# A fused three-layer block: first loads and steps in another order, value products in four corners of the array, the last two experts added by one-hot products

### What is the reference?

```python
# 1024 tokens (16 sequences of 64), width 512, float32 throughout
x = x + cross_attention(layernorm(x), ctx)   # 16 heads of 32, causal, keys and values from ctx (width 128)
x = x + latent_attention(layernorm(x), ...)  # 20 heads, low-rank q (192) and kv (128), rope part 64, causal
h = layernorm(x)
# mixture of experts: 64 experts, top 6 of a softmax over the gate
scores = softmax(h @ gate_w.T); topk_w, topk_idx = top_k(scores, 6)
gx = h_padded[buf_tok]                            # the rows of each expert's tokens, 128 slots
g, u = split(einsum('ech,ehi->eci', gx, gate_up))
eo = einsum('eci,eih->ech', silu(g) * u, down) * buf_w[..., None]
routed = zeros.at[buf_tok].add(eo)                # every row added to its token
shared = silu(h @ sg.T) * (h @ su.T) @ sd.T
x = x + routed + shared
```

### What does the change do?

The loads come as x0, the context of the first tile alone, the key and value weights, and then the constants; the rest of the context is loaded after the first block of mw. The wait on the constants moves from the head of VectorE and TensorE to their first use. In `first_steps` M2 goes ahead of the first transposes, and M3 behind x2T. In `period` the second half is put in another order. The A products of sequence b=1 go to the other half of the partitions, so that the four combinations of weight rows and output columns follow one another, and each engine's copy becomes two. In the end expert 62 too is brought in by a one-hot product, chained with that of 63 in the same bank; the sums are loaded tile by tile, the even one first, and VectorE adds the two sums and then the bank.

```diff
     o = norm(0, "ln1") + job(0, "k", "v", "xT", "q") + norm(1, "ln1")
-    o += score(0, "a0") + both(0, "M0") + rest(0, "a0") + score(0, "a1") + both(0, "M1") + rest(0, "a1")
-    o += job(0, "Ta0") + both(0, "Aa0") + job(1, "xT", "k") + job(0, "Ta1") + both(0, "Aa1") + job(1, "v") + both(0, "M2")
-    o += job(0, "o") + norm(0, "ln2") + job(1, "q") + both(0, "M3") + job(0, "x2T", "a") + both(0, "M4") + job(0, "aT")
+    o += score(0, "a0") + both(0, "M0") + rest(0, "a0") + score(0, "a1") + both(0, "M1") + rest(0, "a1") + both(0, "M2")
+    o += job(0, "Ta0") + both(0, "Aa0") + job(1, "xT", "k") + job(0, "Ta1") + both(0, "Aa1") + job(1, "v")
+    o += job(0, "o") + norm(0, "ln2") + job(1, "q") + job(0, "x2T") + both(0, "M3") + job(0, "a") + both(0, "M4") + job(0, "aT")
     return o
...
         o += job(t + 1, "x2T")
-    o += job(t, "v2_2") + score(t, "b2") + both(t, "Ab0") + job(t, "Tb1") + rest(t, "b2")
-    if nxt:
-        o += job(t + 1, "a")
+    o += job(t, "v2_2") + score(t, "b2") + both(t, "Ab0")
+    if pre:
+        o += job(t + 2, "xT") + rest(t, "b2") + job(t + 2, "k") + job(t, "Tb1") + job(t + 1, "a") + both(t, "Ab1")
+        o += job(t + 2, "q") + job(t, "Tb2") + job(t + 1, "aT") + both(t, "Ab2")
+    elif nxt:
+        o += job(t, "g00") + rest(t, "b2") + job(t, "Tb1") + job(t + 1, "a") + both(t, "Ab1") + job(t, "g01", "Tb2") + job(t + 1, "aT")
+        o += both(t, "Ab2") + job(t, "g02")
     else:
-        o += job(t, "gl0")
-    o += both(t, "Ab1")
-    if pre:
-        o += job(t + 2, "xT", "k") + job(t, "Tb2") + job(t + 2, "q") + both(t, "Ab2") + job(t + 1, "aT")
-    elif nxt:
-        o += job(t, "g00", "Tb2", "g01") + job(t + 1, "aT") + both(t, "Ab2") + job(t, "g02")
-    else:
-        o += job(t, "u00", "Tb2", "gt0") + [("exps", 0, t)] + job(t, "u01") + both(t, "Ab2") + job(t, "u02") + [("top", 0, t)]
+        o += job(t, "gl0") + rest(t, "b2") + job(t, "Tb1", "u00") + both(t, "Ab1") + job(t, "gt0", "Tb2") + [("exps", 0, t)]
+        o += job(t, "u01") + both(t, "Ab2") + job(t, "u02") + [("top", 0, t)]
     o += job(t, "o2") + [("stat", "ln3", t)]
...
             return job_bank[NTH["job"][name, t] % JB]
+
+        def values(name, t, par, b):
+
+            m, half, q = pairs_of(name[1:3]), (par + b) % 2 * DV, slice(b * SQ, (b + 1) * SQ)
+            dst, of = (cT, slice(m.start // 2, m.stop // 2)) if name[1] == "a" else (c2T, slice(m.start, m.stop))
+            src = bank_of(name, t)[half:half + DV, 0:(of.stop - of.start) * P].rearrange("p (a t) -> p a t", t=P)
+            return dst[par * DV:(par + 1) * DV, of, q], src[:, :, q]

...
             for name, dst, src in (
-                    ("consts", cst[:], consts), ("x0", x_all[:, 0], xt[:, 0]), ("ctx", ctxT_all, ctxT), ("wkv", WkvT, wkvT),
+                    ("x0", x_all[:, 0], xt[:, 0]), ("ctx0", ctxT_all[:, 0:P], ctxT[:, 0:P]), ("wkv", WkvT, wkvT), ("consts", cst[:], consts),
                     ("wq", WqT, wqT.rearrange("(k p) n -> p k n", p=P)), ("x1", x_all[:, 1], xt[:, 1]),
-                    ("mw0", mw_all[:, 0], mw[0]), ("mw1", mw_all[:, 1], mw[1]),
+                    ("mw0", mw_all[:, 0], mw[0]), ("ctx", ctxT_all[:, P:TOK], ctxT[:, P:TOK]), ("mw1", mw_all[:, 1], mw[1]),
                     ("wout", WoutT, woutT.rearrange("(k p) n -> p k n", p=P)), ("mw2", mw_all[:, 2], mw[2]),
...

-            sp.wait_ge(added[1][0], 16 * (E // 2 - 1))
-            for h in range(2):
-                half = slice(h * NT // 2, (h + 1) * NT // 2)
-                sp.dma_start(odd_sums[:, half], sums[1][h * TOK // 2:(h + 1) * TOK // 2].rearrange("(t p) d -> p t d", p=P)
-                             ).then_inc(odd_loaded[h][0], 16)
-                sp.wait_ge(added[0][0], 16 * E // 2)
-                for t in range(h * NT // 2, (h + 1) * NT // 2):
-                    sp.dma_start(x_all[:, t], sums[0][t * P:(t + 1) * P]).then_inc(even_loaded[t][0], 16)
+            sp.wait_ge(added[0][0], 16 * (E // 2 - 1))
+            for t in range(NT):
+                sp.dma_start(x_all[:, t], sums[0][tokens(t)]).then_inc(even_loaded[t][0], 16)
+                if t == 1:
+                    sp.wait_ge(added[1][0], 16 * (E // 2 - 1))
+                for k in range(2) if t == 1 else range(t, t + 1) if t else ():
+                    sp.dma_start(odd_sums[:, k], sums[1][tokens(k)]).then_inc(odd_loaded[k][0], 16)
             for t in range(NT):
...
             pool.wait_ge(sums_stored[0], 32)
-            for e in range(E - 1):
+            for e in range(E - 2):
                 if e + G + LEAD < E:
...
                     if name[0] == "A" and name[3] == "x":
-                        m, bank = pairs_of(name[1:3]), bank_of(name, t)
-                        if name[1] == "a":
-                            of = slice(m.start // 2, m.stop // 2)
-                            to(cT[0:P // 2, of], bank[0:P // 2, 0:2 * P].rearrange("p (a b) -> p a b", b=P))
-                        else:
-                            to(c2T[0:DV, m.start:m.stop], bank[0:DV, 0:len(m) * P].rearrange("p (a b) -> p a b", b=P))
+                        wait_filled(act, name, t)
+                        for b in range(2):
+                            dst, src = values(name, t, 0, b)
+                            last = nc.scalar.copy(dst, src)
+                        copies(last, name, t)
                     elif name[0] == "M" and name[2] == "x":
...
                         dst, shape = row.rearrange("p (m r k) -> p r m k", r=2, k=SQ), [P, 2, len(m), SQ]
+                    if n == 0:
+                        dve.wait_ge(loaded["consts"][0], 16)
                     wait_unit(dve, scores_ready, name, t)
...

-            first, token = small[:, 32:40], idx_w[:, 0, E - 1:E]
+            first = small[:, 32:32 + 2 * NT].rearrange("p (c t) -> p c t", t=NT)
             for t in range(NT):
-                last = nc.vector.tensor_scalar(first[:, t:t + 1], token, float(-1 - t * P), None, ALU.add)
+                last = nc.vector.tensor_scalar(first[:, :, t], idx_w[:, 0, E - 2:E], float(-1 - t * P), None, ALU.add)
             last.then_inc(last_known[0], 1)
             dve.wait_ge(last_known[0], 1)
-            for t in range(NT):
-                last = nc.vector.tensor_scalar(last_tokens[:, t], cst[:, C_IOTA:C_IOTA + P], first[:, t:t + 1], None, ALU.is_equal)
+            for c in range(2):
+                for t in range(NT):
+                    last = nc.vector.tensor_scalar(last_tokens[:, c, t], cst[:, C_IOTA:C_IOTA + P], first[:, c, t:t + 1], None, ALU.is_equal)
             last.then_inc(last_known[0], 1)
             with dve.Fori(1, E // R) as i:
                 pairs(i)
             output(E // R - 1, R - 2)
             output(E // R - 1, R - 1)
-            for h in range(2):
-                dve.wait_ge(odd_loaded[h][0], 16)
-                for t in range(h * NT // 2, (h + 1) * NT // 2):
-                    dve.wait_ge(last_filled[0], t + 1)
-                    nc.vector.tensor_tensor(odd_sums[:, t], odd_sums[:, t], last_bank[t][:, :], ALU.add).then_inc(both_added[0], 1)
-                for t in range(h * NT // 2, (h + 1) * NT // 2):
-                    dve.wait_ge(even_loaded[t][0], 16)
-                    dve.wait_ge(both_added[0], t + 1)
-                    nc.vector.tensor_tensor(x_all[:, t], x_all[:, t], odd_sums[:, t], ALU.add).then_inc(out_ready[0], 1)
+            for t in range(NT):
+                dve.wait_ge(even_loaded[t][0], 16)
+                dve.wait_ge(odd_loaded[t][0], 16)
+                nc.vector.tensor_tensor(odd_sums[:, t], odd_sums[:, t], x_all[:, t], ALU.add).then_inc(both_added[0], 1)
+                dve.wait_ge(last_filled[0], t + 1)
+                dve.wait_ge(both_added[0], t + 1)
+                nc.vector.tensor_tensor(x_all[:, t], odd_sums[:, t], last_bank[t][:, :], ALU.add).then_inc(out_ready[0], 1)

...
                 if name == "k":
-                    loads("ctx", "wkv")
+                    loads("ctx0" if t == 0 else "ctx", "wkv")
                     ready()
...
                     ln, src = {"xT": ("ln1", xn1), "x2T": ("ln2", xn2), "x3T": ("ln3", xn3)}[name]
+                    loads("consts")
                     ready()
...
                                 if unit[0] == "a":
-                                    at, cols = par * DV + m % 2 * XD, m // 2 * P + b * SQ
+                                    at, cols = (par + b) % 2 * DV + m % 2 * XD, m // 2 * P + b * SQ
                                     of, w = b * 2 * P + pairs[m] * XD, XD
                                     val = v[rows, of:of + w]
                                 else:
-                                    at, cols = par * DV, m * P + b * SQ
+                                    at, cols = (par + b) % 2 * DV, m * P + b * SQ
                                     of, w = pairs.start * P + b * len(pairs) * DV + m * DV, DV
...
             for t in range(NT):
```

(19 more changed lines are left out.)

### What does the profiler show before the change?

How to read it: one execution, slowest core, us unless ns; L and a number is a source line. 1 busy time by engine, 2 the same in 40 slices (tenths; PEclk the granted TensorE clock), 3 DMA queues, 4 the chain that set the end, 5 groups by cost and what they waited for, 6 DMA issues and landing times.

```text
span 837.9 us, 15760 instructions
## 1 busy us (share of the span) xinstructions
PE 794.2 (95%) x6176; PEld 560.3 (67%) x6176; DVE 389.7 (47%) x875; ACT 250.7 (30%) x470; POOL 256.3 (31%) x221
## 2 busy tenths in 40 slices
PE   4899999999999999999999999999999999999981
PEld 3667677776767767675754566887777776777750
DVE  1557374664737567463446852343322332323324
ACT  2335244362525426244220301222222222212200
POOL 2200212111121211210002413556555655555530
PEclk9999999999999999999999999999999999999997
DMA  8741000000000000030000707999999999999858
GB/s 338 282 158 70 1 14 2 14 2 13 2 2 14 1 13 3 17 117 1 13 1 13 275 1 275 362 333 330 328 328 333 331 325 317 332 333 330 276 109 283
DMA packets 46918, 131.86 MB, mean 157 GB/s; under 512 B 8690, under 2 KB 10226, under 8 KB 46864
## 3 DMA queue, kind: packets, MB, share of 16 engines
q1 hardware_dynamic: 32672, 106.16, 34.1%
q0 software_dynamic: 14192, 24.94, 13.0%
HBM read 114.53 MB, written 24.90 MB: 166 GB/s over the span
## 4 chain that ended last, share of the span: by engine, by line
PE 73%; DMA 20%; DVE 2%; issue 2%; SPq 1%; ACT 0%; POOL 0%; DVEq 0%; POOLq 0%; ACTq 0%
DMA sums<-arena 10%; PE s_all L1121 9%; PE job_bank L948 8%; DMA arena<-experts_w 8%; PE job_bank L1026 7%; PE job_bank L983 5%; PE job_bank L1031 4%; PE job_bank L1050 4%; PE job_bank L922 3%; PE job_bank L917 3%; PE job_bank L1134 3%; PE job_bank L927 2%; PE job_bank L991 2%; PE job_bank L940 2%; PE job_bank L954 2%
## 5 line engine op out<-in xcount | busy, mean ns | idle before, releaser
L1121 PE MATMUL s_all<-arena 128*128 128x128 f32 x1536 | 183.0, 276 | 4.3 <-DMA arena<-experts_w 3.2
L1121 PEld LDWEIGHTS s_all<-arena 128*128 128x128 f32 x1536 | 176.5, 192 | 7.2 <-issue 3.8
L501 POOL DMA_INDIRECT sums<-arena x63 | 99.9, 1586 | 121.5 <-DVE arena L835 79.5
L463 POOL TENSOR_TENSOR arena<-arena,rden 128x512 f32<-128x512 f32 (+1 forms) x40 | 38.3, 956 | 320.5 <-DVE rden L689 320.5
L532 ACT COPY arena<-job_bank 128x512 f32<-128x512 f32 (+4 forms) x146 | 72.0, 501 | 84.4 <-PE job_bank L917 26.4
L643 DVE COPY arena<-job_bank 128x384 f32<-128x384 f32 (+4 forms) x120 | 67.4, 571 | 41.5 <-PE job_bank L1050 26.9
L492 POOL DMA_INDIRECT arena<-x3n_rows,arena x64 | 67.1, 1049 | 41.2 <-issue 35.7
L614 ACT ACTIVATE arena<-s_all 64x384 f32<-64x384 f32 x64 | 30.9, 483 | 143.7 <-PE s_all L1121 143.7
L604 ACT COPY arena<-job_bank 128x512 f32<-128x512 f32 x64 | 37.4, 585 | 121.4 <-PE job_bank L1107 121.4
L835 DVE TENSOR_SCALAR arena<-job_bank,arena 128x512 f32<-128x512 f32 x64 | 45.1, 746 | 55.2 <-PE job_bank L1137 33.3
L948 PE MATMUL job_bank<-arena 128*128 128x512 f32 x160 | 70.0, 592 | 0.0
(11 more groups left out here) (127 smaller groups left out, 1081.7 us busy)
## 6 DMA issues: line engine op xcount, KB each, us to landing
arena<-experts_w SPq DMA_DIRECT2D x64, 640.0 KB, 11.2
arena<-experts_w SPq DMA_DIRECT2D x64, 512.0 KB, 8.0
arena<-mw SPq DMA_DIRECT2D x5, 960.0 KB, 15.4
arena<-woT SPq DMA_DIRECT2D x1, 2560.0 KB, 11.4
sums<-arena SPq DMA_DIRECT2D x8, 256.0 KB, 10.4
x3n_rows<-arena SPq DMA_DIRECT2D x8, 256.0 KB, 2.0
sums<-x_all SPq DMA_DIRECT2D x2, 1024.0 KB, 9.2
arena<-sums SPq DMA_DIRECT2D x2, 1024.0 KB, 6.7
```

The source lines that it names most:

```text
L463: nc.gpsimd.tensor_tensor(p, p, rden[:, n % 3, 0:heads].unsqueeze(2).to_broadcast([P, heads, SQ]), ALU.mult).then_inc(norm_done[0], 1)
L501: nc.gpsimd.indirect_dma_start(sums[e % 2], bass.IndirectOffsetOnAxis(row_of[:, e:e + 1], 0), eo[:, e % G], None, bounds_check=TOK - 1, oo ...
L1121: last = mm(gu_bank[r % 2][:, m * P:(m + 1) * P], w[:, k, m], gxT[:, r % 2, k * P:(k + 1) * P], start=k == 0, stop=k == KD - 1)
```

### What were the times without the change?

| what | value |
|---|---|
| median of 3 runs | 840.64 us |
| the profiled execution's own time | 841.3 us |
| its span | 837.9 us |
| TensorE (PE) busy | 794.2 us, 95% of the span |
| VectorE (DVE), ScalarE (ACT), GpSimd (POOL) busy | 389.7, 250.7, 256.3 us |
| share of TensorE in the chain of work that ended last | 73% |
| share of DMA in that chain | 20%, of it 10% the scatters into the sums |
| line 1050 (the A products) in that chain | 4% |
| mean granted TensorE clock | 0.993 |

### Faster or slower?

The edit saved 2.4% of the run time.

The changed kernel takes 819.75 us (median of 4 runs, 818.45 to 822.16) against 840.46 us for the kernel before on the same chip: a ratio of 0.9758, 95% interval 0.973 to 0.9785, or 20.7 us less. The forecast was 829.2 us with a range of 824 to 834, so the direction came true and the size did not. The profiled executions took 841.3 us (span 837.9) before and 819.61 us (span 817.7) after.

A forecast was written before the change was run, and what follows sets the result against it. TensorE was taken to bound almost the whole kernel, leaving three places to gain: start 4.7, end 4.7 and A products 2 us. These sum to 11.4 us less, so 829.2 us, range 824 to 834.

The forecast's parts named there:

- Using four corners in turn: A products: alternating four corners may shorten weight loading against running products; counted at 2 us.
- the two pictures: A products: either weight loading is halved and some 10 us go, or loading itself binds and nothing goes.
- Reordering the periods: Periods, 137 to 430 us: TensorE is busy 291.2 of 293 us, so at most about 2 us, nothing expected.
- The start: Start: earlier key, value and query weights give 2.7 us, M2 and M3 filling TensorE's pauses another 2; together about 4.7.
- The end: End: first add at about 818 us, last add ending at about 830 instead of 834.6; 4.7 us less.
- The binding term: End: 16 adds of 0.69 us with small gaps set the time once the first add starts, 12 us.
- the step that the loads would run through: End: without the last scatter the loads of the sums run through, first add at about 818 us, before 819.0.
- Time won ahead of the middle reaches the end: Whole kernel: time saved ahead of the 137 to 430 us stretch should reach the end, TensorE setting the pace behind.
- The doubled copies fall on engines with slack: A products: the copies, now two in place of one, fall on engines with slack; no time was counted for them.
- The way to the slower side: A products: corners sharing output columns run one after another, 17 us less the 9.4 gained, 848 us; slower given 0.04.

### Why was the prediction too small, and where it was right?

The change made the kernel 20.7 us faster (840.46 to 819.75 us), and 11.4 us had been forecast: 4.7 for the start, 4.7 for the end, 2 for the A products and nothing for the new order of the period. The main cause is in two halves that need each other: **the A products (probabilities times values) use all four 64 x 64 corners of TensorE's array instead of two, and the new order of the period keeps the time so won from turning into waits.** With the corners taken back, and all else kept, the kernel took 828.44 us, 8.7 more than the changed one; with the old order put back, and all else kept, 825.68 us, 5.9 more. Set against the kernel before of their own occasion (841.44 us) these are 7.7 and 4.9 us. The two figures overlap, as the order is worth its price only beside the corners. The other two parts, the start and the end, gave 5.7 and about 6 us.

- *Using four corners in turn, counted at 2 us ("if it were halved, some 10 us would go, if loading itself binds, nothing").* This is the step that failed, by size. The products went from 34.2 to 21.7 us, 12.5 us less, and of that 7.7 to 8.7 us reached the whole. The 2 us lay between the two pictures without a row of the trace behind it, and half of a line that is 4% of the span would be 17 us, not 10. Of the two pictures neither is the one seen: the start times fit a count in which each corner begins one 64-column instruction per 58 ns, whatever the others do, so 32 instructions over four corners take 0.64 us and over two 1.11 us. The pace of before, 34 ns an instruction, is half of that beat and some filling and draining. The Trainium skill, "TensorEngine Tiling (Array Packing)", section "Tiling Modes", counts four 64 x 64 tiles and says that different tiles load weights and multiply in parallel; the time of these units, cut from 1.11 to 0.64 us, agrees.
- *"Reordering the periods can give at most about 2 us, and I expect nothing from it."* This holds only for the order alone: from the first o2 (the output product of the latent attention) to the last, the kernel before takes 348.02 us, and with the new order but without the corners it is 347.19 us, 0.8 us less. It failed for the change as a whole, because I took each part's worth from the trace of before and added them. In that trace TensorE hardly waits (0.5 us behind the start), since its A products are slow enough to hide the softmax, the normalisation by GpSimd and the copies. With fast products and the old order 9.3 us of waits appear; with the new order 3.2 us. In the same stretch the corners alone give 3.8 us, and both together 7.7.
- *The start, 4.7 us forecast.* It gave 5.66 us in the traces; no run puts the start alone back, and from one execution to the next this part varies by about 1 us. The key and value weights landed at 5.91 us (6 had been estimated), the q products began 2.9 us sooner (2.7 forecast), and two blocks of the products with mw (M2 and M3) went into the two pauses, as said. About 0.4 us is the share of the corners in the two A units of the first tile, 0.67 to 0.46 us each, which the sum for the start had left out.
- *The end, 4.7 us forecast.* It gave 5.95 us in the trace, and with the old end put back alone the kernel took 826.47 us, 6.7 more (5.7 set against its own kernel before). The binding term was named rightly: 16 adds of 0.69 us back to back, 11.2 us against 12 forecast. The first add came 8.8 us after the last down products had begun, against 9.1 forecast, but the step that the loads would run through once the last scatter is gone was only half right. The first even sums are indeed asked for before the last pair of experts is done. The odd sums still wait for the scatter of expert 61, which landed at 799.03 us, and the first add waits for them.
- *Time won ahead of the middle reaches the end.* This was right: the stretch from the last o2 to the last down products is 368.48 us before and 368.75 after.
- *The doubled copies fall on engines with slack.* This was right for the busy time (VectorE 389.7 to 403.5 us, ScalarE 250.7 to 259.7, with all parts of the change), though TensorE waits 1.3 us for ScalarE's copies ahead of the products a, which give the low-rank q and kv.
- *The way to the slower side*, corners that share output columns and then run one after the other, at 848 us. It does not occur: 32 instructions take 0.64 us with such neighbours. With the two inner loops exchanged in the changed kernel, so that neighbours share their weight rows instead, the kernel took 819.95 us, no difference. The Trainium skill, "TensorE: Matmul & The Clock Gate", section "Part 3: Packing small matmuls — row/col tiling", says that a weight load overlaps with running matmuls only where their row groups differ. Here four matmuls over two halves of the rows start in each 58 ns, with neighbours in the same rows too, so the measurement decides, and for these 64 x 64 float32 products the limit is the corner and not the half of the rows. Whether it is the corner of the array or the half of the bank that it writes to, no run separates.

### What carries over to other kernels?

Where small products leave TensorE's array partly empty, count the instructions per corner and not in all: in this kernel the fullest corner set the time, and the order among the corners hardly mattered, so spread them evenly. The second copy that this asked of VectorE and ScalarE was cheap here, as both had slack. After TensorE becomes faster anywhere, read its waits again, as the other engines' chains that were just hidden come out; here an order of steps worth 0.8 us by itself was worth 3.9 us beside the faster products. Do not add up the parts of such a change from the trace of before alone.

### What did the runs show of the hardware that I had not expected?

- In the kernel before, two corners are used in turn. With its two inner loops exchanged, the program gives four instructions to one corner and then four to the other, and still matmuls start two to every 58 ns, and the unit takes 1.15 us against 1.11. How far ahead the engine takes instructions for another corner was not measured.
- By the count of starts, a 64 x 64 float32 instruction with 64 moving columns takes up its corner for 58 ns, though each of its records is 218 ns long; the sum of records says nothing about the pace of such products.
- The time from the last o2 to the last down products hardly depends on what comes before: 368.5 to 369.5 us in all eight kernels that were traced.
